# Expert weights split over twelve blocks, and the last block's rows sent ahead of its sums

## The diff under test

Gate, up and down weights are split from block 4 on: one expert a block in blocks 4 to 11, then two experts' gate and up weights in each of the last four blocks, and four experts' down weights in each of blocks 12 and 13. The high parts of the last eight experts are written over the slots of x that these blocks have freed. The experts are loaded earlier, two a block. In the last block, each row's metadata and normalised values (columns from `META0` on) leave for `best_rows` as soon as slot and weight are known, ahead of the last low part of the shared feed-forward; the residual sums (columns before `META0`) follow when the shared result has been added, after the sends to `second_rows`. The first eight pairs load those two pieces apart. The tables are computed at the end of the last block's step instead of in and after the step behind it.

```diff
@@ sync: loads of experts, and of the first eight pairs
-            with sp.Fori(1, B // 4) as i:
+            with sp.Fori(1, 3) as i:
                 for m in range(4):
                     load_x(4 * i + m, m, i)
-                    load_expert(4 * i + m - 4)
-            for e in range(B - 4, B):
-                load_expert(e)
+                    load_expert(8 * i + 2 * m - 8)
+                    load_expert(8 * i + 2 * m - 7)
+            for m in range(4):
+                load_x(B - 4 + m, m, B // 4 - 1)
...
-                    load_best(4 * i + m, 4 * i + m, at[2 * m:2 * m + 2])
+                    load_best(4 * i + m, 4 * i + m, at[2 * m:2 * m + 2], start=META0)
+
+            wait_apart(sp, last_sums_sent, W * J)
+            for i in range(2):
+                at = starts_of(8 * i)
+                for m in range(4):
+                    load_best(4 * i + m, 4 * i + m, at[2 * m:2 * m + 2], end=META0)
@@ tensor: the step behind the last block, ahead of shared_down_of
+                if last:
+                    pe.wait_ge(tab_step, 18)
+                    for c in range(4):
+                        end = pe.matmul(misc[0:1, c * P:(c + 1) * P], table_cols[:, c:c + 1], ident[:],
+                                        start=True, stop=True)
+                    end.then_inc(count_done, 1)
@@ scalar: before inner_hi(k - 1, 1); in the last block after turned_out
+                def expert_hi():
+
+                    if not known(s, 4) or isinstance(s, int) and s >= B:
+                        return
+                    if not isinstance(s, int):
+                        act.wait_ge(raw_w_in, 2 * W * (s - 3))
+                        act.activation(w_hi[:, bass.ds(s - 4, 1), :], raw_w[:, bass.ds(s - 4, 1), :], ACT.Copy).then_inc(
+                            w_hi_ready, 1)
+                        act.wait_ge(raw_down_in, W * (s - 3))
+                        act.activation(wd_hi[:, bass.ds(s - 4, 1), :], raw_down[:, bass.ds(s - 4, 1), :], ACT.Copy).then_inc(
+                            wd_hi_ready, 1)
+                    else:
+                        e = E // 2 + 2 * (s - B + 4)
+                        act.wait_ge(raw_w_in, 2 * W * E)
+                        act.wait_ge(xc_ready, 2 * s + 2)
+                        act.activation(w_hi[:, e:e + 2, :], raw_w[:, e:e + 2, :], ACT.Copy).then_inc(w_hi_ready, 1)
@@ vector: half step; expert_lo mirrors expert_hi with the subtractions
+                if last:
+                    tables_out()
                 if tail:
                     gated_inner(k - 1, 1)
...
+                if not last_back:
+                    expert_lo()
                 if tail and not last:
                     places(k - 1)
...
-                if last_back:
-                    expert_lo(2)
                 if tail:
                     add_shared(0)
...
                     slots(k, m)
-                    expert_lo(2)
-                if last:
-                    steps_to_table(s, 18, 22)
+                    odds_of(k)
+                    odds_total(k)
+                    best_weight(k, m)
+                    steps_to_table(0, 22)
@@ vector: results_out
                 if second:
-                    dve.wait_ge(sums_in[r], 2 * W * (n - HALF // 16 + 1))
+                    dve.wait_ge(sums_in[r], 2 * W * (n - HALF // 16 + 2))
+                elif isinstance(n, int) and n == 0:
+                    dve.wait_ge(sums_in[r], 2 * W)
@@ gpsimd: half step
+                if last:
+                    second_weight(k - 1, mt)
+                    wait_apart(pool, slots_ready, 2 * k)
+                    wait_apart(pool, id_ready, k)
+                    wait_apart(pool, probs_ready, k)
+                    for j in range(J):
+                        send_best(j, start=META0)
                 if tail:
                     inner_lo(k - 1, 1)
...
-                    for j in range(2 if last else J):
+                    for j in range(J):
                         send_second(j)
...
-                if last:
-                    send_second(2)
-                    send_second(3)
```

More of the change, by code:

```diff
@@ L83, in preln_gated_scan_and_routed_experts @@
         table_cols = sb("table_cols", [P, 8])
-        bx = [sb(f"bx{a}", [P, 2, 2 * KC * P], F32R) for a in range(2)]
-        b_innerT = [sb(f"b_innerT{a}", [P, 2, 2 * P], F32R) for a in range(2)]
         wd_hi = sb("wd_hi", [P, E, D], F32R)
@@ L94, in preln_gated_scan_and_routed_experts @@
         raw_down = sb_a("raw_down", [P, E, D])
+        first_hi = sb_a("first_hi", [P, E // 2, GU], F32R)
         xs = sb_a("xs", [P, SLOTS * J, D])
@@ L148, in preln_gated_scan_and_routed_experts @@
         growth_i = act_s[:, 1, 0:2 * TOP * E].bitcast(I32).rearrange("q (a k e) -> q a k e", a=2, k=TOP)
+        assert E // 2 * GU == SLOTS * J * D
         w_lo = sb("w_lo", [P, E, GU], F32R)
@@ L153, in preln_gated_scan_and_routed_experts @@
         w_hi = sb("w_hi", [P, E, GU], F32R)
+        bx = [sb(f"bx{a}", [P, 2, 2 * KC * P], F32R) for a in range(2)]
+        b_innerT = [sb(f"b_innerT{a}", [P, 2, 2 * P], F32R) for a in range(2)]
         y = sb("y", [P, RING, 2, D])
@@ L242, in preln_gated_scan_and_routed_experts @@
         filled = sem("filled")
+        last_sums_sent = sem("last_sums_sent")
         sums_filled = sem("sums_filled")
@@ L358, in starts_of, with load_best @@
                 return [sp.snap(r, min_val=0, max_val=ROWS - P) for r in regs]
-            def load_best(q, r, at):
+            def load_best(q, r, at, start=0, end=META1):
                 for h in range(2):
-                    sp.dma_start(ring[:, 2 * r + h, 0:META1], best_rows[bass.ds(at[h], P), :]).then_inc(rows_in[r], W)
+                    sp.dma_start(ring[:, 2 * r + h, start:end], best_rows[bass.ds(at[h], P), start:end]).then_inc(
+                        rows_in[r] if end == META1 else sums_in[r], W)
             def load_second(q, r, at):
@@ L586, in _ @@
             half_steps(pe, half)
[L588 to L592, removed]
             pe.wait_ge(tab_step, 22)
@@ L652, in eight_pairs @@
                         if first and m == 0:
-                            pe.wait_ge(w_lo_ready, E // 2)
-                            pe.wait_ge(wd_lo_ready, E // 4)
+                            pe.wait_ge(w_lo_ready, E // 2 + E // 4)
+                            pe.wait_ge(wd_lo_ready, E // 2 + E // 8)
                         gate_up(q, m % 2, at[here:here + 2])
@@ L690, in half @@
                 xn_next = not isinstance(s, int) or s + 2 < B
-                pairs_split = 0
-                def expert_hi(count):
-                    nonlocal pairs_split
-                    if last_back:
[L696 to L699, removed]
-                def down_hi():
[L702 to L706, removed]
+                def expert_hi():
[13 more added lines that the diff above has]
+                        act.activation(w_hi[:, e:e + 2, :], raw_w[:, e:e + 2, :], ACT.Copy).then_inc(w_hi_ready, 1)
+                def down_hi():
+                    if isinstance(s, int) and B - 4 <= s < B - 2:
+                        e = E // 2 + 4 * (s - B + 4)
+                        act.wait_ge(raw_down_in, W * E)
+                        act.activation(wd_hi[:, e:e + 4, :], raw_down[:, e:e + 4, :], ACT.Copy).then_inc(wd_hi_ready, 1)
                 def gates_out(g):
@@ L743, in half @@
                     act.activation(states[:], misc[0:N, :], ACT.Tanh).then_inc(decay_ready, 1)
+                if not last_back:
+                    expert_hi()
                 if tail:
                     inner_hi(k - 1, 1)
[L746 to L751, removed]
                 if front:
@@ L779, in half @@
                         turned_out(h2T[0], tr[g], g, h2T_hi)
-                expert_hi(4)
+                if last_back:
+                    expert_hi()
                 if front:
@@ L797, in half @@
                     silu_out(1)
-                expert_hi(2)
             act.wait_ge(attn_w_in, W * 9)
@@ L927, in _, with steps_to_table, tables_out @@
                 lambda: dve.scalar_tensor_tensor(table_cols[:, 4:6], way, (P - 1) / 2, over, ALU.mult, ALU.add))
[L929 to L936, removed]
+            def steps_to_table(at, end):
+                for m in range(at, end):
+                    if m == 0:
+                        dve.wait_ge(count_done, 1)
+                    else:
+                        dve.wait_ge(tab_step, m)
+                    table_steps[m]().then_inc(tab_step, 1)
+            def tables_out():
+                dve.wait_ge(count_done, 2)
+                rows_of = misc[0:1, :].rearrange("q (a k t) -> q a k t", a=2, k=TOP)
+                dve.tensor_copy(starts[:], misc[0:1, 0:TOP * P]).then_inc(tab_ready, 1)
+                dve.tensor_copy(weights_at[:].rearrange("q (k t) -> q k t", k=TOP),
+                                rows_of[:, 1, :, 0:HALF]).then_inc(tab_ready, 1)
             def turned_rest(dst, bank, g):
@@ L1044, in next_newton @@
```

(55 more changed lines are left out.)

## The computation

```python
# attn(x): x is the normalised input
a = tanh(x @ WA.T);  b = x @ WB.T
g = sigmoid(x @ Wg.T + bg);  dx = x @ WD.T + bD
h_t = a_t * h_{t-1} + b_t                      # scan over the 512 positions
y = (h @ WC.T) * g + dx * (1 - g)

# ffn(x): x is the normalised input
shared = (silu(x @ shared_gate_w) * (x @ shared_up_w)) @ shared_down_w
probs = softmax(x @ router_w);  coeff = the two best probs of each token, 0 elsewhere
routed = sum over e of ((silu(x @ gate_w[e]) * (x @ up_w[e])) @ down_w[e]) * coeff[:, e]

x = x + attn(layernorm(x))
out = x + (routed + shared of layernorm(x))
```

## Baseline

| what | in the profiled execution |
| --- | --- |
| busy TensorE / VectorE / GpSimd / ScalarE | 630.4 / 521.3 / 422.5 / 320.2 us |
| chain that ended last, by engine | TensorE 48%, issue 15%, GpSimd 13%, VectorE 11%, ScalarE 9% |
| busy TensorE in 200 to 250 us | 48.03 of 50 us |
| busy TensorE in 395 to 405, 405 to 415 us | 6.54 and 5.97 of 10 us, granted clock 0.66 and 0.62 |
| busy TensorE in 430 to 450 us | 8.81 of 20 us, granted clock 0.67 |
| busy TensorE in 450 to 500 us | 46.59 of 50 us, granted clock 0.98 |
| one indirect send of 128 rows to `best_rows` | 1136 ns mean, 64 of them |

### Its profile

One profiled execution on the slowest core, in us unless ns is written; L12 is line 12 of the kernel. 1 busy time (PEld: TensorE's weight loads), 2 busy tenths in 40 slices (PEclk: granted clock), 3 DMA queues, 4 the chain that ended last, 5 costly groups with the idle time before them and its releaser, 6 DMA issues.

```text
span 723.0 us, 16924 instructions
## 1 busy us (share of the span) xinstructions
PE 630.4 (87%) x4404; PEld 575.9 (80%) x4405; DVE 521.3 (72%) x1570; ACT 320.2 (44%) x647; POOL 422.5 (58%) x529
## 2 busy tenths in 40 slices
PE   2689999999999999999987764999999969999993
PEld 1579888988988898888976653988898869888892
DVE  8757878787887888778678672667767646766672
ACT  4356445653654455545644421433343323433340
POOL 3213676567655765576557532466766746767765
PEclk9989998998998999898999576999999989999997
DMA  8901441234123322921112207477777558778760
GB/s 252 337 27 35 140 140 63 86 133 140 57 106 119 139 72 90 306 102 72 40 67 89 88 31 262 127 233 243 234 246 245 172 154 242 234 228 249 240 214 14
DMA packets 77916, 109.69 MB, mean 152 GB/s; under 512 B 11495, under 2 KB 54813, under 8 KB 77862
## 3 DMA queue, kind: packets, MB, share of 16 engines
q1 hardware_dynamic: 61990, 66.84, 31.1%
q0 software_dynamic: 15872, 42.24, 15.5%
HBM read 58.37 MB, written 54.85 MB: 157 GB/s over the span
## 4 chain that ended last, share of the span: by engine, by line
PE 48%; issue 15%; POOL 13%; DVE 11%; ACT 9%; DMA 2%; SPq 1%; POOLq 1%; DVEq 0%; ACTq 0%
PE zv L415 16%; PE dn L415 8%; PE tr L409 7%; POOL best_rows L1400 5%; PE gu L415 5%; POOL second_rows L1394 4%; ACT ring L673 3%; PE cb L415 3%; PE misc L555 2%; PE zv L457 2%; POOL x_c L1385 2%; PE misc L415 2%; ACT xn L673 2%; PE cb L409 2%; ACT state_parts L732 1%
## 5 line engine op out<-in xcount | busy, mean ns | idle before, releaser
L415 PE MATMUL zv<-w_hi,bx 128*128 x640 | 126.1, 299 | 0.0
L457 PE MATMUL zv<-wgd,xT 128*128 128x256 f32 x768 | 112.2, 300 | 0.0
L1464 POOL DMA_INDIRECT sums<-y,target x80 | 78.9, 986 | 51.4 <-DVE y L1280 25.0
L1464 POOL DMA_INDIRECT out<-y,target x80 | 78.9, 986 | 45.6 <-issue 22.4
L457 PEld LDWEIGHTS zv<-wgd,xT 128*128 128x128 f32 x768 | 102.7, 193 | 2.0
L415 PEld LDWEIGHTS zv<-w_hi,bx 128*128 128x128 f32 x640 | 96.0, 194 | 4.7
L409 PE MATMUL tr<-ident,ring 128*128 128x128 f32 x448 | 67.6, 280 | 24.0 <-issue 13.2
L1400 POOL DMA_INDIRECT best_rows<-ring,slot x64 | 72.7, 1136 | 18.8 <-issue 17.0
L1394 POOL DMA_INDIRECT second_rows<-ring x64 | 70.0, 1093 | 21.2 <-issue 16.0
L1264 DVE TENSOR_TENSOR bx<-tr,bx 128x512 fp32r<-128x512 f32 x80 | 55.3, 691 | 37.5 <-ACT bx L837 24.7
L837 ACT ACTIVATE bx<-tr 128x512 fp32r<-128x512 f32 x79 | 47.3, 598 | 76.4 <-PE tr L409 76.4
(11 more groups left out here) (197 smaller groups left out, 1468.5 us busy)
## 6 DMA issues: line engine op xcount, KB each, us to landing
ring<-best_rows SPq DMA_DIRECT2D x80, 258.0 KB
ring<-second_rows SPq DMA_DIRECT2D x80, 130.0 KB
ring<-sums SPq DMA_DIRECT2D x80, 128.0 KB
xs<-in_x SPq DMA_DIRECT2D x16, 512.0 KB, 4.1
best_rows<-fill_rows SPq DMA_DIRECT2D x2, 2064.0 KB, 16.7
second_rows<-fill_rows SPq DMA_DIRECT2D x2, 1040.0 KB, 11.6
raw_w<-in_gate_w SPq DMA_DIRECT2D x16, 128.0 KB, 3.8
raw_w<-in_up_w SPq DMA_DIRECT2D x16, 128.0 KB, 4.3
```

Source lines behind the costliest of these rows:

```text
L415: last = pe.matmul(dst, lhs(a, c), rhs(b, c), start=m == 0, stop=m == len(steps) - 1)
L457: end = pe.matmul(two[:, h], xT[a][:, c, rows], wgd[b][:, c, at:at + D], start=False, stop=at == 0 and h == 1 and (a, b, c) == (1, 0, KC - 1))
L1464: pool.indirect_dma_start(out=rows, out_offset=bass.IndirectOffsetOnAxis(ap=target[:, r, h:h + 1], axis=0), in_=y[:, r, h, :], in_offset=N ...
```

## Forecast, written ahead of the run

Between the two parts, one serial chain through the last block was taken as the bound, not TensorE. The terms -11 + 4.5 + 2.5 - 1.5 = -5.5 us gave 718.8 us, range 712 to 724.

## Timing with the edit

The edit cost 0.84% of the run time.

The changed kernel took 731.53 us (median of 11 runs, 728.34 to 732.94), the kernel before in the same runs 724.28 us (721.39 to 727.75). The ratio is 1.0084, 95% interval 1.0061 to 1.0107: slower, by about 6 us by the ratio (the medians lie 7.25 us apart). The profiled execution took 728.30 us, 3.2 us less than the median; its span is 726.5 us (723.0 us before). Blocks are counted from 0, and a block's logits are the result of its router.

The account below looks back on a forecast made before the run.

Parts of the forecast that it names:

- a third of these 7.4 us: Blocks 4 to 11: of 7.4 us of added VectorE work, a third was expected to show, 2.5 us lost.
- The rival story: Subtractions in blocks 4 to 13 delay normalisation fully (about 10 us), late sums stall the second part: about 727 us; slower 0.11.
- The second part starts 11 us earlier: Between the parts: without splits and the wait for the shared feed-forward, first transpose at about 435 instead of 446.02 us.
- Blocks 12 to 14 come out 1.5 us better: Blocks 12 to 14: without the doubled down-weight splits, a gain of 1.5 us.
- 4.5 us lost: Start of the second part: late sums loaded by about 450 us, wanted by the first result at 445.5: 4.5 us lost.

## Looking back

### Why the prediction was wrong

**The outcome and its main cause.** The prediction was 718.8 us, 5.5 us faster; measured were 731.53 us against 724.28 us, a ratio of 1.0084 (1.0061 to 1.0107). The cause is where VectorE's low-part subtractions of the expert weights stand in blocks 4 to 14: ahead of the work that makes `h2T`, the normalised rows turned for the router, for which the next router products wait. With these subtractions alone moved behind `h2T`, nothing taken away, the changed kernel took 710.77 us instead of 731.53, and its blocks 4 to 11 took 23.60 us each instead of 26.22 (before the change 23.88). In the two profiled executions blocks 4 to 11 are 18.7 us longer after the change, blocks 12 to 14 are 0.3 us longer, the way from there to the first result of the second part is 14.7 us shorter and the rest 0.9 us shorter: 3.4 of the 3.5 us by which their spans differ.

**The step that failed: "a third of these 7.4 us" for the added work in blocks 4 to 11.** It was argued from busy shares: TensorE busy for 48.75 of 50 us, VectorE for 40.52, so most of VectorE's extra 0.92 us a block would find an idle moment. Measured were 2.34 us a block, 18.7 us over the eight blocks, against the 2.5 us in the sum. Four things were wrong in it.

- VectorE's work between the scan and `h2T` is on the path of a block. The time from one block's logits (its router's result) to the next divides into: to the scan, from the scan to the subtraction into `state_parts` (the scan's states, split into high and low part), from there to `h2T`, from there to the next logits. The means of blocks 4 to 11 are 10.66 + 2.23 + 7.41 + 3.58 = 23.88 us before and 10.82 + 2.34 + 9.27 + 3.79 = 26.22 us after. Of the 2.34 us, 1.86 are in the third piece, in which VectorE works through its program in order. Of VectorE's 4.70 us of idle time in a block before the change, 3.55 us lie outside this piece and could not take up work that was put there. TensorE's high share hid this, since it mixes two kinds of block. In the kernel before, block 5 took 23.59 us, with TensorE busy for 22.40 us at a granted clock of 0.97 and waiting 1.15 us for `h2T`; block 6 took 24.14 us, with TensorE busy for 24.08 us at 0.89 and no such wait (0.06 us).
- The subtractions take 0.69 + 0.42 us a block, not 0.92, and they push small operations into GpSimd's way. In block 7 of the changed kernel an addition of 128x128 elements took 1.38 us instead of 0.29, from 218.62 to 220.00 us, while GpSimd's addition ran from 218.53 to 219.85. Over blocks 4 to 11 the two small operations (`place`, `placed`) took 972 and 658 ns in the mean, against 285 and 292 before: 1.05 us a block. Own time and this holding are 1.11 + 1.05 = 2.16 us; VectorE's idle time in the third piece fell from 1.15 to 0.78 us, and what is left makes up most of the 1.86. The Trainium skill ("SBUF — State Buffer", "Who interferes with whom") says that a VectorE instruction with two SBUF inputs contends with a GpSimd instruction that reads SBUF, and that the lock between them is exclusive; the trace agrees, with 1391 ns as the longest addition of this form where 299 ns was the longest before. The kernel before had one such holding, in its last block: `placed` took 1.26 us from 419.66 us, while GpSimd's subtraction ran from 419.48 for 1.29 us.
- The clock takes a part. With the same 9.04 us from `state_parts` to `h2T`, two blocks of the kernel before with unused work added to both engines took 24.79 us at a mean granted clock of 0.93 and 25.83 us at 0.89. At full clock a block took 22.76 us with 7.27 us in this piece and 24.33 us with 8.69 us, so the piece itself passes in full as well. From before to after, the mean clock of blocks 4 to 11 fell from 0.924 to 0.899. An estimate from this, length times the missing share of the clock, is 1.8 us a block before and 2.7 us after, so up to 0.8 us of the 2.34; no run changed the clock of the changed kernel and nothing else.
- The delays do not add up one by one. Two VectorE subtractions of the same sizes with unused results cost the kernel before 0.43 us a block (729.14 us in all), two such ScalarE copies nothing (23.86 us a block, 724.95 us), and both together 1.51 us a block (738.01 us). With VectorE's alone the small operation was held in five of the eight blocks, 0.60 us in the mean, with both in all eight, 1.02 us; and the mean clock was 0.965 in the one and 0.924 in the other. In the changed kernel, moving ScalarE's high-part copies alone into its own wait brought 5.3 us back (726.24 us), moving VectorE's subtractions alone 20.8 us. So VectorE's part is the main cause and ScalarE's makes it worse.

**The rival story, named as the way to the other side, had half of the mechanism.** It said that the subtractions in blocks 4 to 13 delay the chain in full, for about 10 us, and that late sums would eat the early start, 727 us in all. The delay in these blocks was 21.7 us, twice the full price, since the holding and the lower clock came on top; the sums cost nothing.

**"The second part starts 11 us earlier": right in direction, too small.** From the logits of block 14 to the first matrix product of the second part it took 60.41 us before and 47.41 us after, 13.0 us less, and to its first result 70.28 and 55.55 us, 14.7 us less. (The transpose at 446.02 us, from which the 11 us were counted, belongs to the second four in the kernel before; the first four start at 443.81.) With the splits scheduled as before and all the rest of the change kept, the kernel took 715.59 us (ratio 0.9897, interval 0.9834 to 0.9960): the early rows, late sums and early tables pay by themselves.

**"Blocks 12 to 14 come out 1.5 us better": did not happen.** From the logits of block 11 to those of block 14 it took 72.81 us before and 73.09 us after. These blocks also have low-part subtractions ahead of `h2T`; with these moved, the kernel that took 710.77 us needed 68.53 us there.

**"4.5 us lost" to sums that come too late: did not happen, but the margin was small.** The first result row starts at 461.04 us, when its product has ended (460.24 + 0.72 us). The early rows were not what the second part waited for in the end: 22 table steps ran ahead of the last gated product, which came at 440.88 us although its last matrix product had ended at 434.76; the shared feed-forward behind it ended at 448.90, and only then came the first transposes, at 449.61. The prediction let the sums land 8 us after the first transposes and be loaded 7 us later, with the first result wanted 10.5 us after the transposes. Measured were 7.4 us to the landing (457.00 us), 3.4 us from there to the last DMA packet of the first pair's loads (about 460.4 us; issued at 458.00 and 458.54), and 11.4 us to the first result. So what failed in this term is the time for the load, about half of what was put, and the sums came only about 0.6 us early.

**What stays open.** VectorE's work alone costs 0.43 us a block in the kernel before, but 1.57 us in the changed kernel with ScalarE's part moved (25.45 against 23.88 us). The holding is 0.60 against 1.01 us and the granted clock 0.965 against 0.911 in these two; by the estimate used above the clock takes up to 1.4 us a block more in the second, enough for the whole difference of 1.14 us. Why the small operations meet GpSimd in five of eight blocks of the one and in all eight of the other, and why the clock stayed up in the one although five of its blocks have the same wait for `h2T`, no run told apart.

### What to carry to other kernels

Spreading work over earlier stages was free here where it went into an engine's wait, and dear where it went into an engine that merely has idle time elsewhere: look for the wait in the chain of one period, and put the work behind the last operation that others wait for. Before an instruction is inserted, look at what the instructions behind it will newly run beside; a small VectorE operation with two SBUF inputs can be held for a whole GpSimd operation. A TensorE that is busy for 97% may still be paced by another engine in part of the blocks: take the blocks one by one, see whether TensorE waits there for the other engine, and compare blocks in which that engine's work takes equally long, and blocks at an equal granted clock, before either is called the cause.

### What the runs showed of the hardware

- A held operation can be cheap or dear by its place alone: with the low parts moved behind `h2T`, the subtraction `wd_lo` (128x256) took 1759 ns instead of 419, more than the holding before the move, and the kernel was the fastest of all.
- A wait of about 1.16 us for `h2T` was followed in some blocks by the lower of TensorE's two clock levels (1.2 instead of 2.4 GHz): in the kernel before, the router's 16 products behind such a wait took 2.60 us in block 7, at a mean clock of 0.71, and 1.96 us in a block without it. In the changed kernel each of blocks 4 to 11 has this wait, and seven of them a mean clock of 0.89 or 0.90; in the kernel before about every second one has the wait.
- It is not a fixed sequence: with the two unused VectorE subtractions in the kernel before, five of the eight blocks had a wait of 1.05 to 1.17 us as well, the products behind it took 1.96 us at full clock, and the mean clock of the eight blocks was 0.96.
- What the clock costs: with VectorE's time from `state_parts` to `h2T` equal (9.04 us), a block of the kernel before with unused work on both engines took 24.79 us at a mean clock of 0.93 and 25.83 us at 0.89; in the kernel before with ScalarE's copies added, two blocks with 7.62 us there took 23.37 and 24.33 us at 0.93 and 0.89.
